# The odd cores' joined block in a new order of its pieces, with the pair's border at token 1280

**Trace summary.** The page is one execution under the profiler, slowest core; times in us unless marked ns, Lnnn a source line. Parts: engine busy times, 40 slices in busy tenths (PEclk is TensorE's granted clock), DMA queues, the critical chain, the costliest instruction groups (busy, mean ns, idle before and its releaser), DMA issues. The chain is left out here.

```text
span 789.0 us, 10981 instructions; the slowest of 8 cores (769.7 to 789.0 us)
## 1 busy us (share of the span) xinstructions
PE 658.3 (83%) x3824; PEld 482.7 (61%) x3824; DVE 556.1 (70%) x1139; ACT 413.4 (52%) x722; POOL 310.3 (39%) x223
## 2 busy tenths in 40 slices
PE   4979888999999699999997849855963967998985
PEld 1656676888888578989993525222411516876765
DVE  0896777777777657655565877975796666999953
ACT  2754342232222245433335567777768669998940
POOL 3420463021100010015522555634544465999950
PEclk9999977999999879999999858986995997999999
DMA  6434403000000000000002000000000004111220
GB/s 139 147 70 146 160 1 85 0 1 1 1 0 1 0 1 1 2 1 1 2 8 80 1 0 1 0 1 2 0 1 0 3 1 78 51 61 41 53 76 34
DMA packets 20486, 24.73 MB, mean 31 GB/s; under 512 B 5348, under 2 KB 15798, under 8 KB 20166
## 3 DMA queue, kind: packets, MB, share of 16 engines
q1 hardware_dynamic: 20422, 23.93, 10.6%
HBM read 22.53 MB, written 1.39 MB: 30 GB/s over the span
## 5 line engine op out<-in xcount | busy, mean ns | idle before, releaser
L2663 DVE TENSOR_TENSOR_SCAN h<-da,state,PS 128x384 f32<-128x384 f32 (+1 forms) x128 | 99.0, 861 | 6.5 <-PE PS L2518 5.2
L997 DVE SCALAR_TENSOR_TENSOR acc<-PS,rw,acc 128x192 f32<-128x192 f32 x192 | 70.7, 413 | 34.5 <-PE PS L914 16.6
L2275 ACT ACTIVATE PS<-dt,a_neg 128x1024 f32<-128x1024 f32 (+1 forms) x72 | 73.8, 1037 | 19.4 <-DVE h L2405 11.1
L825 POOL TENSOR_TENSOR mix<-attn,rw 128x1024 f32<-128x1024 f32 x16 | 30.4, 1905 | 108.2 <-PE PS L1242 79.0
L2646 POOL TENSOR_TENSOR hc<-h,c_sb 128x768 f32<-128x768 f32 (+1 forms) x43 | 66.3, 1557 | 14.1 <-DVE h L2663 13.8
L2518 PE MATMUL PS<-ident,tok 128*128 128x128 f32 x320 | 59.5, 294 | 12.2 <-DVE h L2663 8.3
L914 PE MATMUL PS<-wmoh_hi,xhi 128*128 128x512 f32 x192 | 63.0, 410 | 3.1 <-POOL xlo L874 3.1
L914 PE MATMUL PS<-wmoh_hi,xlo 128*128 128x512 f32 x192 | 61.6, 402 | 0.0
L914 PE MATMUL PS<-wmoh_lo,xhi 128*128 128x512 f32 x192 | 61.5, 402 | 0.0
L2405 DVE TENSOR_TENSOR h<-PS,u 128x1024 f32<-128x1024 f32 (+1 forms) x36 | 40.4, 1132 | 27.8 <-ACT PS L2275 23.2
L2062 POOL TENSOR_TENSOR dt<-dt,u 128x1024 f32<-128x1024 f32 x16 | 39.0, 2435 | 53.1 <-ACT dt L2271 53.1
(11 more groups left out here) (298 smaller groups left out, 1720.4 us busy)
## 6 DMA issues: line engine op xcount, KB each, us to landing
toep<-kernel_rows SPq DMA_DIRECT2D x1, 4096.0 KB, 19.6
scratch<-in_Wmoh SPq DMA_DIRECT2D x2, 1536.0 KB, 8.7
c_sb<-bc_rows SPq DMA_DIRECT2D x16, 192.0 KB, 3.1
xT<-in_xT SPq DMA_DIRECT2D x4, 512.0 KB, 7.1
tok<-in_x SPq DMA_DIRECT2D x1, 2048.0 KB, 13.9
c_sb<-bc_rows SPq DMA_DIRECT2D x16, 128.0 KB, 2.8
wo_in<-in_Wo SPq DMA_DIRECT2D x1, 1024.0 KB, 5.6
w_x_in<-in_W_in SPq DMA_DIRECT2D x2, 512.0 KB, 5.8
```

The source lines that it names most:

```text
L825: pool.tensor_tensor(mix[:, i % 2, :, :], attn[:, i, :].unsqueeze(1).broadcast_to([P, EXPERTS, EHD]), rw[:, i, :].unsqueeze(2).broadcast_t ...
L997: op = dve.scalar_tensor_tensor(acc[:, i % 2, e % 4, :], expert(e), rw[:, i, e:e + 1], acc[:, i % 2, e % 4, :], ALU.mult, ALU.add)
L2275: act.activation(exp_of(w, k), dt[:, :, cols(w, k)], ACT.Exp, scale=a_neg[:, n:n + 1]).then_inc(ex_d, 1)
L2663: dve.tensor_tensor_scan(h[:, s_ % 2, m, 0:width], da[:, s_ % 2, m, 0:width], fill_bank(("b", s_, m))[:, 0:width], first, ALU.mult, ALU.ad ...
```

**Timings so far.**

| | us |
|---|---|
| time, median of 3 runs | 791.63 (791.23 to 792.32) |
| time of the profiled execution | 790.78 |
| its span, core 1 (slowest) | 789.0 |
| spans of cores 3, 5, 7 | 785.6, 787.4, 787.7 |
| spans of cores 0, 2, 4, 6 | 769.7, 771.4, 772.0, 775.5 |

**Computes.**

```python
x_in, z = split(x @ W_in); u = silu(causal_conv(x_in) + conv_b)      # 512 channels
B, C = split(u @ W_x); dt = softplus(u @ W_dt + b_dt)                 # 16 states
h_t = exp(dt_t * A) * h_{t-1} + (dt_t * u_t) * B_t
y_t = sum_n h_t[:, n] * C_t[n]
out = ((y + u * D) * silu(z)) @ W_out
```

**Change tried.** The border moves from token 1408 to 1280. The even core has 1280 tokens instead of 1408, the odd core's own tokens are two quarters of 384 instead of 384 and 256. The third window before the border has 16 steps of two tiles; before, it had 16 of two tiles and 16 of one. GpSimd takes every third step instead of every fourth. All positions of the pieces are now in tables, and most are new:

```diff
-SPLIT = 1408
+SPLIT = 1280
-SECOND = Part(SEQ, SPLIT, [(SPLIT, 384), (SPLIT + 384, 256)], False)
+SECOND = Part(SEQ, SPLIT, [(SPLIT, 384), (SPLIT + 384, 384)], False)
...
+    ACT_AT = {"bc": 9, "b": 12, "factor": 19, "exp_ln": (12, 15, 20, 21), "sums": (22, 27, 30, 31),
+              "tap": (14, 21, 23, 26), "silu": 28, "high": (28, 29, 31, 31)}
+    DVE_AT = {"sums": 0, "early": 28, "clip": (9, 12, 15, 19), "b": 28, "sum": (12, 18, 25, 28),
+              "conv": (12, 20, 23, 24), "dtu": (25, 28, 30, 31), "low": (2, 3)}
+    POOL_AT = {"low": (4, 5), "softplus": (10, 18, 20, 27), "edge": 22}
+    PE_AT = {"bc": 0, "turn_b": 3, "state": 11, "dt": (0, 2, 2, 2, 3, 3, 4, 5, 5, 5, 6, 6),
+             "in_proj": (3, 6, 8, 9), "turn_dtu": (9, 11, 12, 14), "turn_sums": (7, 10, 12, 13)}
...
-    pooled = [[k for k in range(len(x)) if k % 4 == 1] for x in steps]
+    pooled = [[k for k in range(len(x)) if k % 3 == 1] for x in steps]
...
@@ TensorE: positions before
-                    if p == 2:
+                    if p == PE_AT["turn_b"]:
-                    if w and p == 4:
+                    if w and p == PE_AT["state"]:
-                    if 1 <= p <= 5:
-                        for y in range(10 * (p - 1), min(10 * p, 3 * KI * KI)):
-                    if c + 1 < CHUNKS and p in (6, 8, 10, 11):
-                    if c < CHUNKS_BEFORE and p in (7, 9, 12, 13):
@@ ScalarE: positions before
-                    if k == 6:
                         copy_bc(c)
-                    elif k == 10:
                         keep_b(c)
-                    elif w and k == 8:
-                    elif k in (11, 12, 14, 16):
-                        exp_ln(c, (11, 12, 14, 16).index(k))
-                    if c < CHUNKS_BEFORE and k in (20, 24, 30, 31):
-                    if c + 1 < CHUNKS and k in (18, 22, 26, 28):
-                if c + 1 < CHUNKS:
                     for m in range(KI):
-                        silu(c + 1, m)
-                    act.preload_act_table_set("natural_log_exp_and_others")
-                    for m in range(KI):
-                        high(c + 1, m)
+                    if c + 1 < CHUNKS:
+                        if k == ACT_AT["silu"]:
+                            for m in range(KI):
+                                silu(c + 1, m)
+                            act.preload_act_table_set("natural_log_exp_and_others")
+                        for m in range(KI):
+                            if k == ACT_AT["high"][m]:
+                                high(c + 1, m)
@@ VectorE: positions before
-                    if w and k == 2:
                         dve.tensor_copy(sums, bank(0)).then_inc(sk, 1)
-                    if w and k == 11:
-                    if k in (8, 10, 12, 14):
-                    if c < CHUNKS_BEFORE and k in (15, 18, 22, 26):
-                    if c + 1 < CHUNKS and k in (17, 21, 25, 28):
-                    if c < CHUNKS_BEFORE and k in (19, 23, 29, 31):
```

More of the change, by code:

```diff
@@ L1911, in late_inputs @@
     CLIP = 40.0
+    ACT_AT = {"bc": 9, "b": 12, "factor": 19, "exp_ln": (12, 15, 20, 21), "sums": (22, 27, 30, 31),
[5 more added lines that the diff above has]
+             "in_proj": (3, 6, 8, 9), "turn_dtu": (9, 11, 12, 14), "turn_sums": (7, 10, 12, 13)}
+    LOW_BY_POOL = 2
     CHUNKS_BEFORE = -(-before // CHUNK)
@@ L1964, in late_inputs @@
     ring = []
-    for w in range(CHUNKS - 1):
-        c, later, turned = w + 1, w + 2 < CHUNKS, w + 1 < CHUNKS_BEFORE
-        ring += [("B", c, 0), ("T", c, 0), ("T", c, 1)] + ([("S", w, 0)] if w else []) + [("T", c, 2), ("T", c, 3)]
-        for m in range(KI):
[L1969 to L1974, removed]
+    for c in range(1, CHUNKS):
+        for p in range(WINDOW // 2):
+            ring += [("B", c, 0)] if p == PE_AT["bc"] else []
+            ring += [("S", c - 1, 0)] if p == PE_AT["state"] and c > 1 else []
+            for m in range(KI):
+                ring += [("T", c, m)] if p == PE_AT["dt"][3 * m] else []
+            for m in range(KI):
+                ring += [("I", c + 1, m)] if c + 1 < CHUNKS and p == PE_AT["in_proj"][m] else []
+            for m in range(KI):
+                ring += [("D", c, m)] if c < CHUNKS_BEFORE and p == PE_AT["turn_dtu"][m] else []
+                ring += [("R", c, m)] if c < CHUNKS_BEFORE and p == PE_AT["turn_sums"][m] else []
     place = {unit: x for x, unit in enumerate(ring)}
@@ L2052, in _ @@
             for w in range(CHUNKS_BEFORE):
[L2053 to L2058, removed]
                 for k in range(WINDOW):
                     if k in pooled[w]:
+                        if k == pooled[w][0]:
+                            pool.wait_ge(wk if w else wk_act, KI * w if w else KI)
                         pool.wait_ge(ex_p, numbers[w, k] + 1)
                         pool.tensor_tensor(product(w, k), product(w, k), u[:, :, cols(w, k)], ALU.mult).then_inc(wr_p, 1)
[L2063 to L2066, removed]
+                    for m in range(LOW_BY_POOL):
+                        if k == POOL_AT["low"][m]:
+                            low(pool, w + 1, m, ul)
+                    for m in range(KI):
+                        if k == POOL_AT["softplus"][m]:
+                            softplus(w + 1, m)
+                    if w + 2 < CHUNKS and k == POOL_AT["edge"]:
+                        conv_edge(w + 2)
         @block.tensor
@@ L2104, in dt_term, with dt_slice @@
                                  start=(x == 0), stop=(x == 3 * KI - 1))
+            def dt_slice(c, m, q):
+                if q == 0:
+                    claim(("T", c, m))
+                    pe.wait_ge(uh, KI * (c + 1))
+                if m == 0 and q == 2:
+                    pe.wait_ge(ul, KI + LOW_BY_POOL * c)
+                    pe.wait_ge(ul_dve, (KI - LOW_BY_POOL) * c)
+                for x in range(KI * q, KI * (q + 1)):
+                    last = dt_term(c, m, x)
+                if q == 2:
+                    last.then_inc(dr, 1)
             def turn_dtu(c, m):
@@ L2183, in _ @@
                         last.then_inc(mm, 2)
-                    if p == 0:
+                    if p == PE_AT["bc"]:
                         claim(("B", c, 0))
                         bc_proj(c)
-                    if p == 2:
+                    if p == PE_AT["turn_b"]:
                         turn_b(c)
-                    if w and p == 4:
+                    if w and p == PE_AT["state"]:
                         claim(("S", w, 0))
                         by_state(home("S", w))
-                    if 1 <= p <= 5:
-                        for y in range(10 * (p - 1), min(10 * p, 3 * KI * KI)):
[L2194 to L2204, removed]
@@ L2205, in _ @@
-                    if c + 1 < CHUNKS and p in (6, 8, 10, 11):
-                        m = (6, 8, 10, 11).index(p)
-                        claim(("I", c + 1, m))
-                        in_proj(c + 1, m)
-                    if c < CHUNKS_BEFORE and p in (7, 9, 12, 13):
[L2210 to L2214, removed]
+                    for m in range(KI):
+                        for q in range(3):
+                            if p == PE_AT["dt"][3 * m + q]:
+                                dt_slice(c, m, q)
@@ new lines, in _ @@
+                    for m in range(KI):
+                        if c + 1 < CHUNKS and p == PE_AT["in_proj"][m]:
+                            claim(("I", c + 1, m))
+                            in_proj(c + 1, m)
+                    for m in range(KI):
+                        if c < CHUNKS_BEFORE and p == PE_AT["turn_dtu"][m]:
+                            claim(("D", c, m))
+                            turn_dtu(c, m)
+                        if c < CHUNKS_BEFORE and p == PE_AT["turn_sums"][m]:
+                            claim(("R", c, m))
+                            turn_sums(c, m)
@@ L2320, in _ @@
                         decay(w, k)
-                    if k == 6:
+                    if k == ACT_AT["bc"]:
                         copy_bc(c)
-                    elif k == 10:
+                    if k == ACT_AT["b"]:
                         keep_b(c)
-                    elif w and k == 8:
+                    if w and k == ACT_AT["factor"]:
                         act.wait_ge(fa, w)
                         act.activation(factor, factor, ACT.Exp).then_inc(fr, 1)
-                    elif k in (11, 12, 14, 16):
-                        exp_ln(c, (11, 12, 14, 16).index(k))
-                    if c < CHUNKS_BEFORE and k in (20, 24, 30, 31):
-                        keep_sums(c, (20, 24, 30, 31).index(k))
-                    if c + 1 < CHUNKS and k in (18, 22, 26, 28):
-                        first_tap(c + 1, (18, 22, 26, 28).index(k))
-                if c + 1 < CHUNKS:
-                    for m in range(KI):
-                        silu(c + 1, m)
-                    act.preload_act_table_set("natural_log_exp_and_others")
-                    for m in range(KI):
-                        high(c + 1, m)
```

(50 more changed lines are left out.)

**Outcome.** Run time went down by 1.6%.

The changed kernel took 779.23 us (median of 4 runs; before 791.98), a ratio of 0.9837 with a 95% interval of 0.9811 to 0.9862. The forecast was 784 us.

A forecast was written before the change was run, and what follows sets the result against it. The prediction took odd core 1 to set the end, with no engine full throughout its joined block. It summed 791.6 - 18 - 11 + 20 = 782.6, shaded to 784 us, range 775 to 795.

The forecast's parts named there:

- Windows 1 and 2: Core 1's joined block, first two windows (67.8 and 69.2 us): new order and GpSimd's products together save 9 us each, 18.
- moved pieces: In each full window, SiLU, table loads and high halves go beside the last decays, other pieces are spread: 5 us less.
- The third step: GpSimd at every third step takes three products in 32 off VectorE, 1.22 us each: 3.7 us less per full window.
- Window 3: Last window of core 1's joined block loses its 16 steps of one tile: 36 us for 47.3, 11 less.
- Scan and output: Odd core scans 768 tokens, 64 scans of 384 columns instead of 256: 17.7 us more; one more output tile, 2.
- The shade of 1.4 us for delayed decays: Forecast raised from 782.6 to 784 us, since filler pieces displaced into the early steps can delay decays there.
- The even cores stay behind: Even cores lose 128 tokens and do not set the end; the change is priced on odd core 1.
- The rival: New order only shifts waits: 4 us come back per full window, 8 in the third; 795 us; slower given 0.21.

**Why the prediction came out near, and which step of it failed.**

The main cause of the faster kernel: ScalarE's SiLU, table loads and high halves stood behind the last decay of each window, and VectorE ran dry while they ran (7.2 us idle). They now run beside the last decays, and with GpSimd at every third step ScalarE reaches them before VectorE's backlog is worked off. With both of these undone the changed kernel took 794.3 us; the two together bring it to 779.2. That is 15.1 us, more than the 12.8 us of the whole change.

- **Windows 1 and 2, forecast 18 us less: 19.2 less** (67.8 and 69.2 to 59.9 and 57.9 us). The total was right by luck, for the terms behind it were not. The forecast added 5 us per window for moved pieces, an amount that it took from no row, and 3.7 us per window for three products taken off VectorE, each valid by itself. Put in one after the other, in this order, the border alone took 3.1 us off the two windows, for which the forecast had nothing; the moved pieces took 5.0 where it had 10; the third step took 11.1 where it had 7.4 (2.2 less by kernel time: the third window grew by 1.0, and the rest lies outside these windows).
- **The third step is the step that failed.** It was forecast as a gain of its own, by unloading VectorE. Alone in the kernel before it made that 7 us slower (798.6 us); with the SiLU still late in the new order it gave nothing (794.5 against 794.3); only beside the early SiLU was it worth 8.9 us of the kernel's time. And VectorE was not unloaded: it was busy 56.0 us in window 1, against 52.6 before, since its operations whose tensors all lie in SBUF wait for GpSimd's products. What the trace shows in its place is a shorter wait of ScalarE: at position 28 the decay is GpSimd's instead of VectorE's, so ScalarE does not wait 5.86 us for a PSUM buffer ahead of the SiLU, and VectorE does not stand idle for 4.70 us behind it (5.39 in window 2). These two are 10.1 of the 15.2 us of idle time that the third step takes away there. No run moved this one decay alone, with GpSimd's share left at a fourth, so how much the place of the decay gives and how much the larger share stays open.
- **Window 3, forecast 36 us for 47.3: 32.6.** The mechanism was right and the term too small by 3.4 us. The border alone made it 34.9, by dropping the 16 steps of one tile; the order gives the rest. As forecast, the end is the chain that makes the chunk's own dt: GpSimd's last product ends at 617.8 us, when the state is done too.
- **Scan and output, forecast 20 us more: 21.6.** From the first scan to the last it is 16.4 us more (100.3 us before, 116.7 after) for a forecast of 17.7; behind the scan 4.6 us more instead of the 2 estimated for one more tile, as the second quarter's gates grew as well; between the state and the first scan 0.6 us more.
- **The shade of 1.4 us for delayed decays** was not needed. The 4.8 us between 784 and 779.2 are this shade, the 3.4 us of the third window and the 1.2 us of the first two, less the 1.6 us of the scan and output, and some tenths.
- **The even cores stay behind: true, and it hides something.** With the new order and the third step but the border left at 1408, the odd core ended at 766.9 us and the even ones at up to 775.1: 776.5 us for the kernel, the same ratio to before as the whole change. The border takes 41 us off an even core and puts 9.6 us on an odd one. On its own it made the kernel 1.1% slower (798.5 us). The forecast counted it as a cost on the odd core, rightly, but did not see that without it another core would set the end.
- **The rival** (only 4 us gained per full window and 8 in the third, 795 us) is close in its number to what the kernel does with the SiLU late, 794.5 us, but not in its terms: there window 1 was no shorter than before (68.1 us), window 2 was by 2.9 us and window 3 by 14.9. It did not come true because the SiLU moved and the third step came with it.

**What to carry to other kernels.**

Price a move of work between engines by whom it lets run ahead too, and not by the work taken away alone: here GpSimd's third step made the kernel 7 us slower, left it as it was or made it 9 us faster, by where ScalarE's block of pieces stood. Put the pieces that stop the feeding engine where the fed engine has a backlog, and let the item just ahead of them need no buffer that the backlog holds. Before a border between cores is moved, ask which core sets the end on either side of it: here the new order gave the same time with the old border and the new one.

**What the runs showed of the hardware.**

A VectorE operation on one column with two inputs in SBUF took 0.16 us in the joined block before and up to 2.25 us after. In the timeline of the changed kernel it starts at 515.59, 0.11 us behind a GpSimd product, and ends at 517.84, when that product (515.48 to 517.82) has ended. A VectorE product with one input in PSUM stays at 1.22 us beside the same GpSimd work. The Trainium skill, "SBUF — State Buffer", section "SBUF: two separate sides", says that a VectorE operation with two SBUF inputs and a GpSimd operation that reads SBUF take turns on a shared pair of ports, the later one blocked for the whole of the other. The trace agrees, with these 2.25 us for 0.16.

It is not only operations with two inputs. A VectorE copy of 64 columns from SBUF to SBUF took 2.19 us beside a GpSimd product, and ended at 522.82, 0.08 us behind it; with GpSimd at every fourth step (second view) the same copy found GpSimd idle and took 0.21 us:

```profile
520.37 2.37 POOL L2068 TENSOR_TENSOR dt<-dt,u 128x1024 f32<-128x1024 f32 x1
520.63 2.19 DVE L2388 COPY h<-b_cols 128x64 f32<-128x64 f32 x1
```

```profile
521.43 0.21 DVE L2388 COPY h<-b_cols 128x64 f32<-128x64 f32 x1
```

GpSimd pays too: in the kernel before, with GpSimd at every third step, its product of 512 columns, 1.28 us otherwise, took 2.07 us at 503.51, while VectorE's running sum (503.03 to 504.51) was under way.
